# Turning row 1's first state with VectorE and DMA instead of TensorE

## What was changed

Row 1's normalized rows (xn) are transposed in 32 x 32 squares on VectorE, right after they are made, into xs (free by then). SyncE then issues 16 transfers of 32 KB, which place the squares in outs[1], ahead of all state transfers. ScalarE makes row 1's h from outs[1] instead of from ps_a, and does so after slot 0's tanh instead of before it. TensorE's eight transposes in slot 0 and slot 1's wait for h before its mix are gone. Beside that, GpSimd adds W5's halves before the low halves of U3, W4 and W3 instead of after, ScalarE splits W5 before r's sigmoid instead of after, and VectorE takes W5's low half before r*h instead of after.

```diff
# SyncE
+            def move_first():
+                by_place = x2_squares[1].rearrange("p (e j n) -> p e j n", e=G, j=J)
+                sp.wait_ge(first_squared, 1)
+                for g in range(G):
+                    for e in range(G):
+                        sp.dma_start(outs[1][quadrant(e), :, tile(g)],
+                                     by_place[quadrant(g), e, :, :]).then_inc(first_moved, 16)
...
+            move_first()
             for c in range(BACKS):
                 move_state(c)
# GpSimd
             gate_sum(W3, 0)
+            gate_sum(W5, 2)
...
             weight_rest(pool, W3)
-            gate_sum(W5, 2)
# TensorE
-                if c == 1:
-                    pe.wait_ge(h_init, ROWS * J)
...
-                if c == 0:
-
-                    turn_first(1)
# ScalarE
             def first_state(s):
                 for j in range(J):
-                    act.wait_ge(turned, J * s + j + 1)
-                    act.activation(h[s][:, j, :], (ps_z, ps_a)[s][j][:], ACT.Relu).then_inc(h_init, 1)
+                    if s == 0:
+                        act.wait_ge(turned, j + 1)
+                    else:
+                        act.wait_ge(first_moved, 16 * G * G)
+                    act.activation(h[s][:, j, :], (ps_z[j][:], outs[1][:, j, :])[s], ACT.Relu).then_inc(h_init, 1)
...
                     norm_second(3, 1)
+                    split_weight(W5)
                     act.wait_ge(gate_bias_ready, 1)
...
-                if c == 0:
-                    split_weight(W5)
...
-                if c == 0:
-                    first_state(1)
...
                                        bias=gate_bias[:, BIAS_V, j:j + 1]).then_inc(v_ready, 1)
+                    if c == 0:
+                        first_state(1)
# VectorE
+                    dve.wait_ge(xn_ready, T * 3 + T)
+                    squares_of_nat(xn[1], x2_squares[1]).then_inc(first_squared, 1)
                 for j in range(J):
                     dve.wait_ge(hu_copied, J * c + j + 1)
                     dve.wait_ge(r_done, J * c + j + 1)
                     dve.tensor_tensor(r[:, j, :], ps_r[j][:], hu[:, j, :], ALU.add).then_inc(r_sum_ready, 1)
+                if c == 0:
+                    weight_rest(dve, W5)
                 for j in range(J):
                     dve.wait_ge(r_ready, J * c + j + 1)
                     dve.tensor_tensor(r[:, j, :], r[:, j, :], h[s][:, j, :], ALU.mult).then_inc(rh_ready, 1)
-                if c == 0:
-                    weight_rest(dve, W5)
```

More of the change, by code:

```diff
@@ L113, in adjacency_blocks_kernel @@
         opposite_moved = [sem(f"opposite_moved{c}") for c in range(BACKS)]
+        first_squared, first_moved = sem("first_squared"), sem("first_moved")
         x2_squared, x2_moved = sem("x2_squared"), [sem(f"x2_moved{s}") for s in range(ROWS)]
@@ L362, in mixed_ready, with turn_first @@
                 pe.wait_ge(a_lo_ready, J * q + j + 1)
-            first_bank = [ps_z, ps_a]
-            def turn_first(s):
-                pe.wait_ge(xn_ready, T * (2 + s) + T)
+            def turn_first():
+                pe.wait_ge(xn_ready, T * 2 + T)
                 for j in range(J):
                     for t in range(T):
-                        mm = pe.transpose(nodes_of(first_bank[s][j][:], t), xn[s][:, t, tile(j)], ident[:])
+                        mm = pe.transpose(nodes_of(ps_z[j][:], t), xn[0][:, t, tile(j)], ident[:])
                     mm.then_inc(turned, 1)
@@ L399, in slot @@
                             if (j, i) == (0, HILO):
-                                turn_first(0)
+                                turn_first()
                             for k in range(T):
```

## What the kernel has to compute

```python
h = relu(layernorm(x))                       # first layer
x = x + (adj @ h) @ W0 + b0
h = relu(layernorm(x))                       # the first state of the gated layer
h0 = h
for _ in range(3):                           # three steps
    a  = adj @ h                             # in_mat and out_mat are both adj
    av = concat([a, a])
    z  = sigmoid(av @ W3.T + b3 + h @ U3.T + bu3)
    r  = sigmoid(av @ W4.T + b4 + h @ U3.T + bu3)
    hv = tanh(av @ W5.T + b5 + (r * h) @ U5.T + bu5)
    h  = (1 - z) * h + z * hv
out = x + h
```

## Where the time went without the edit

| what | number |
|---|---|
| measured time, two runs | 150.11 us (149.64 to 150.59) |
| profiled execution, time / span | 148.92 us / 147.4 us |
| cores, shortest and longest span | 146.6 and 147.4 us |
| busy PE / DVE / ACT / POOL | 95% / 73% / 52% / 16% |
| PE's share of the chain that ended last | 85% |
| granted TensorE clock, by core | 0.995 to 1.0 |
| row 1's h on ACT (L579, two) in slot 0 | starts 43.50 us, 1.07 us busy |
| row 1's h_hi on ACT (L582, two) | starts 44.45 us, 1.16 us busy |
| row 1's h_lo on DVE (L759, two) | starts 50.49 us, 1.29 us busy |
| row 0's state into squares on DVE (L784, two) | starts 51.69 us, 1.30 us busy |
| row 0's h_lo on DVE (L759, two) | starts 52.91 us, 1.25 us busy |
| slot 1's a_lo on DVE (L748, two) | starts 54.08 us, 1.28 us busy |
| W5's and U5's low halves on DVE (L188) | start 41.05 and 42.85 us, 0.69 us each |

### Its profile

One profiled execution on the slowest core, in us unless ns is written; L12 is line 12 of the kernel. 1 busy time (PEld: TensorE's weight loads), 2 busy tenths in 40 slices (PEclk: granted clock), 3 DMA queues, 4 the chain that ended last, 5 costly groups with the idle time before them and its releaser, 6 DMA issues.

```text
span 147.4 us, 2550 instructions; the slowest of 8 cores (146.6 to 147.4 us)
## 1 busy us (share of the span) xinstructions
PE 139.5 (95%) x665; PEld 117.1 (79%) x665; DVE 107.2 (73%) x228; ACT 76.7 (52%) x140; POOL 23.9 (16%) x41
## 2 busy tenths in 40 slices
PE   4889899999999999999999999999999999999980
PEld 4767779888888888888888888888888888888980
DVE  1697999789796896868768868179492694463893
ACT  4385336566995531964247644467344493142740
POOL 2313418339000041000500004000022000000000
PEclk9999999999999999999999999999999999999998
DMA  4999303700300002120121101211003110030004
GB/s 112 178 282 314 115 4 45 100 0 0 71 7 0 0 26 80 46 57 9 45 73 48 52 5 31 71 52 50 13 9 89 44 50 27 0 142 2 0 4 142
DMA packets 8850, 8.83 MB, mean 60 GB/s; under 512 B 2050, under 2 KB 6148, under 8 KB 8836
## 3 DMA queue, kind: packets, MB, share of 16 engines
q1 hardware_dynamic: 7888, 7.35, 17.5%
q0 software_dynamic: 944, 1.31, 4.9%
q10 hardware_dynamic: 4, 0.00, 0.0%
HBM read 4.46 MB, written 1.05 MB: 37 GB/s over the span
## 4 chain that ended last, share of the span: by engine, by line
PE 85%; DMA 6%; DVE 3%; issue 2%; SPq 2%; DVEq 0%; ACT 0%; ACTq 0%
PE ps_a L332 22%; PE ps_z L343 8%; PE ps_z L342 8%; PE ps_z L341 8%; PE ps_v L343 7%; PE ps_v L342 7%; PE ps_v L341 7%; DMA xs<-x 6%; PE ps_r L332 4%; PE ps_r L343 4%; PE ps_r L342 4%; PE ps_r L341 4%; PE ps_v L356 2%; SPq L205 1%; PE ps_z L356 1%
## 5 line engine op out<-in xcount | busy, mean ns | idle before, releaser
L312 POOL DMA_DIRECT2D staging<-staging x16 | 7.9, 507 | 66.5 <-DVE staging L784 66.5
L574 ACT ACTIVATE a_hi<-ps_a 128x512 fp32r<-128x512 f32 x14 | 8.4, 598 | 18.6 <-PE ps_a L332 18.6
L748 DVE TENSOR_TENSOR a_lo<-ps_a,a_hi 128x512 fp32r<-128x512 f32 x14 | 9.5, 687 | 8.6 <-ACT a_hi L574 8.6
L332 PE MATMUL ps_a<-adj_hi,nat_hi 128*128 128x512 f32 x56 | 15.6, 391 | 0.1
L332 PE MATMUL ps_a<-adj_lo,nat_hi 128*128 128x512 f32 x56 | 15.4, 391 | 0.0
L332 PE MATMUL ps_a<-adj_hi,nat_lo 128*128 128x512 f32 x56 | 15.3, 389 | 0.0
L810 DVE TENSOR_TENSOR r<-ps_r,hu 128x512 f32<-128x512 f32 x12 | 8.2, 691 | 9.4 <-PE ps_r L343 9.4
L606 ACT ACTIVATE r<-r,gate_bias 128x512 f32<-128x512 f32 x12 | 8.4, 724 | 11.8 <-DVE r L810 11.8
L834 DVE TENSOR_TENSOR v<-v,z 128x512 f32<-128x512 f32 x10 | 6.9, 694 | 9.4 <-ACT v L638 9.4
L332 PEld LDWEIGHTS ps_a<-adj_hi,nat_lo 128*128 128x128 f32 x56 | 10.5, 188 | 2.2
L332 PEld LDWEIGHTS ps_a<-adj_hi,nat_hi 128*128 128x128 f32 x56 | 10.4, 188 | 2.4 <-issue 0.3
(11 more groups left out here) (117 smaller groups left out, 334.7 us busy)
## 6 DMA issues: line engine op xcount, KB each, us to landing
staging<-staging SPq DMA_DIRECT2D x48, 32.0 KB, 1.9
xs<-x SPq DMA_DIRECT2D x4, 256.0 KB, 5.8
staging<-adj_t SPq DMA_DIRECT2D x4, 256.0 KB, 6.6
outs<-xs SPq DMA_DIRECT2D x32, 32.0 KB, 1.9
w_sum<-gate_weights SPq DMA_DIRECT2D x3, 256.0 KB, 9.0
w_sum<-gate_weights POOLq DMA_DIRECT2D x3, 256.0 KB, 4.4
w_sum<-u_weights SPq DMA_DIRECT2D x2, 256.0 KB, 8.5
staging<-staging POOLq DMA_DIRECT2D x16, 32.0 KB, 1.8
```

Source lines behind the costliest of these rows:

```text
L312: pool.dma_start(landed_square(e, (e + 2) % G), state_square(e, (e + 2) % G)).then_inc(opposite_moved[c], 16)
L332: return pe.matmul(mix_bank[q][j][:], rows[s][:, k, tile(j)], columns[:, k, :], start=start, stop=stop, skip_group_check=True)
L574: act.activation(to, sums, ACT.Copy).then_inc(a_hi_ready, 1)
L748: dve.tensor_tensor(to, sums, high.bitcast(F32), ALU.subtract).then_inc(a_lo_ready, 1)
```

## Measured

Change in run time: +2.6%.

| what | before | after |
|---|---|---|
| measured median | 149.34 us (10 runs) | 153.47 us (11 runs) |
| ratio after / before | | 1.0257, 95% interval 1.0219 to 1.0294 |
| profiled execution, time / span | 148.92 / 147.4 us | 152.57 / 151.0 us |
| cores, shortest and longest span | 146.6 and 147.4 us | 148.8 and 151.0 us |
| PE's share of the chain that ended last | 85% | 70% |

The ratio leaves out disturbed runs, which the medians of single runs contain; 149.3 us times the ratio is 153.1 us. The change cost 3.8 us. Nearly all of it is there when slot 1's W4 product begins on the slowest core of each profile (core 3 before, core 0 after): 59.70 - 55.95 = 3.75 us, and the spans of these cores differ by 151.0 - 147.4 = 3.6 us.

A forecast was written before the change was run, and what follows sets the result against it. The prediction took TensorE to bound the kernel: 0.88 us of transposes leave its chain, but waits of about 0.5 us ahead of U3 and 0.8 us ahead of W4 make a loss of 0.3 us, giving 150.4 us, range 149.3 to 151.6 us.

The forecast's parts named there:

- What bounds the kernel, and what the change removes: Slots 0 and 1: TensorE's matmuls form the chain without a gap; eight transposes, 0.88 us, leave it.
- Serial issues make the state late: SyncE issues sixteen transfers one after another, the first near 38.8 us, so the state does not keep up with TensorE.
- When the state lands: Row 1's state: last issue starts near 48.1 us, 2.1 us to landing, there at about 50.2 us.
- From landing to the gates: Slot 1: h_lo starts at 51.9 us, first a_lo is ready at 56.2 us, W4 product begins at about 56.3 us.
- The sum: Slot 1: waits of about 0.5 us before U3 and 0.8 us before W4 turn 0.88 us into 0.3 us loss.
- The other moves: Slot 0: W5 sooner and squares ahead of r's sum delay r*h by about 0.9 us, within the slack ahead of U5.
- The range and the rival: Range 149.3 to 151.6 us; rival: 0.75 us per issue, state 2.5 us later, 153 us; slower by over 2% 0.06.

## Review

### Why the prediction was wrong

The main cause: the 16 transfers that turn row 1's first state are issued by one queue, one after another, for 11.8 us, and the state lands at 51.7 us, when TensorE is already done with slot 1's adjacency product. TensorE idles 2.7 us ahead of the U3 product, and on some cores its clock then falls to half, so that the next product takes 1.6 us longer too. With the same transfers shared between two queues the kernel took 148.36 us, a ratio to the kernel before of 0.9961, where the change as made had 1.0257. The prediction was 150.4 us, at most 151.6; the time is 153.1 to 153.5 us. Two steps of it failed: the landing of the state was put 1.5 us too early, and the fall of the clock behind the wait had no term at all.

- **What bounds the kernel, and what the change removes.** The prediction held that TensorE's matmuls are the path and that eight transposes, 0.88 us, leave it. That was right in kind: in the changed kernel slot 1's adjacency product starts at 46.2 to 47.0 us on the eight cores instead of 46.7 to 47.6. With the transfers left out or shared between two queues, 0.5 to 0.6 us of it showed in the end.
- **Serial issues make the state late.** Right, and the measured cause. With the transfers left out, and all else of the change kept, the ratio to before was 0.9964.
- **When the state lands.** This term of the sum was mis-sized by 1.5 us, 50.2 us forecast and 51.72 us measured. The forecast took fifteen issues at 0.59 us and one at 1.09 us. In the trace the long issue took 2.05 us, 0.96 us more, the fifteen steps have 0.04 us each between one issue and the next, together 0.6 us, and the last issue starts at 49.86 us instead of 48.1. The landing, 1.86 us after its issue's start, was a little quicker than the 2.1 us assumed. The 1.09 us came from one core of the profile before; its eight transfers of this shape show longest issues of 0.67 to 2.08 us on the eight cores, and the kernel ends with the slowest of them. The changed kernel's longest single issue is 1.9 to 2.5 us by core.
- **From landing to the gates.** The forecast put h_lo 1.7 us after the landing and the first a_lo 4.3 us after that. Both held within 0.2 us: h_lo at 53.57 us, 1.85 us after the landing, a_lo ready at 57.8 us. The split of the wait was misread: the forecast had TensorE wait 0.5 us ahead of U3 and 0.8 us ahead of W4, but the U3 product waits for both halves of h_lo, so nearly the whole wait stood ahead of U3, in one piece of 2.7 us. On core 1, which kept its clock, the W4 product started at 57.83 us, against 56.3 us forecast; 1.25 us of that is the landing, at 51.45 us on this core, and the rest is small terms on the way.
- **TensorE's clock.** This term was missing altogether. After the wait the granted clock fell from full to 0.50 on three cores of eight in the profiled execution, that is from 2.4 to 1.2 GHz, and the matmuls of the U3 product went from 0.23 to 0.43 us. The Trainium skill's page "TensorE: Matmul & The Clock Gate", in the section "Wait — 56ns, not 53.3ns?", puts matmuls of 512 columns 426.7 ns apart at 1.2 GHz; the trace agrees, with 0.43 us. From the start of the U3 product to that of W4, core 0 took 59.70 - 55.12 = 4.58 us, and core 1, which kept its clock, 57.83 - 54.85 = 2.98 us: 1.6 us less. With 22 transposes that compute nothing needed on TensorE during the wait, and the state nearly as late, no core's mean clock fell below 0.992 and the ratio was 1.0157 instead of 1.0257. So the clock is about 1.5 us of the loss; up to 0.4 us of this difference may be that the state came a little sooner in those runs.
- **The sum.** Against the version in which the state is never late (0.9964), lateness costs 1.9% or 2.9 us and the clock 1.0% or 1.5 us, together 4.4 us, of which the removed transposes give 0.5 us back. That leaves the 3.8 us measured. Set against the forecast: it had the W4 product begin 0.35 us later than before, and on core 0 it began 3.75 us later. Of the 3.4 us between, 1.5 us are the landing, 1.6 us the clock and 0.3 us small terms on the way. The two totals stand closer than that, 150.4 and 153.1 us, by luck: the forecast added its 0.3 us to 150.11 us, the mean of two runs, and ten runs of the kernel before have a median of 149.34 us.
- **The other moves.** The forecast that W5's earlier sum and split, and VectorE's squares ahead of r's sum, stay within the slack was right: W5's moves alone gave a ratio of 1.0016 (0.9976 to 1.0055), and all of these together, without the transfers, were no slower than before.
- **The range and the rival.** The rival named was 0.75 us for each issue, the state 2.5 us later and 153 us, and only 0.06 was put on anything slower by over 2%. Its condition came about, though not by slower issues: from the first start to the last the steps average (49.86 - 38.61) / 15 = 0.75 us, because of the one long issue and the 0.04 us between them. Its sum was off: at 0.75 us a step the last issue would start at 50.05 us and the state land at 52.15 us, 1.95 us later than the 50.2 us forecast, and measured were 1.5. That its 153 us is near the measured time is luck in part, since it too stands on 150.11 us and has no term for the clock. A longer wait was priced as its own length and no more. Here 2.9 us of lateness brought 1.5 us of lower clock with it.

### What to carry to other kernels

Before moving work from a bound engine to transfers, count the issues: here 16 of them at 0.6 us and more filled 11.8 us, longer than slot 0 left between the squares and the use of the state, though each transfer was only 32 KB. Two queues halved that to 5.5 us. The Trainium skill's page "DMA: Bandwidth & Descriptors", section "Issuing engines are not separate DMA queues", says that issuing from several engines saves only the sequencer's time of issuing, and that this is usually small beside the transfer; the first half agrees with the trace, and for these transfers it was not small, as 16 issues filled 11.8 us while one transfer landed in 1.9 us. Take the longest issue of all cores, not of one, since the slowest core is what is measured. And price a new wait of a TensorE that was busy without a gap above its length, because the clock may fall behind it; a few useless transposes in the gap tell the two apart.

### What the runs showed of the hardware

- Equal gaps did not do the same to the clock. In one execution, waits of 2.7 us brought it down on cores 0, 3 and 4, while waits of 2.6, 2.8 and 3.1 us left it at full on cores 1, 2 and 6. Over the ten runs of the changed kernel that its ratio rests on, 26 core spans with a mean clock of 0.996 or more have a median of 149.25 us, 49 at 0.986 to 0.989 one of 151.0 us, and 5 at 0.977 or 0.978 one of 151.9 us. In each of these runs at least one core fell, and the slowest sets the time.
- A core's mean clock falls that low now and then without this gap too, but seldom: 9 of 200 core spans in the 25 runs of the kernel before have 0.989 or less, and 3 of 160 in the runs without the transfers and with two queues, where the changed kernel has 54 of 80. With TensorE kept busy through the wait it was 0 of 32.
- On every core of the changed kernel's profiled execution one issue in the row of sixteen took 1.9 to 2.5 us instead of 0.6. In the profiled execution with the transposes the longest was 1.1 to 2.3 us by core, and in SyncE's row of eight with two queues 0.7 to 2.1 us. In the stretch around it, 43.5 to 46.5 us on core 0 of the changed kernel, the queue that the profile calls instruction moved one packet:

```profile
q8 instruction: 1, 0.02, 3.6%
```

  The same stands near the long issue of 2.08 us on core 5 of the kernel before. That SyncE waited for its next instructions is a guess from this nearness; no run took it apart.
